# The expert weight of each tile loaded over ScalarE's queue instead of SyncE's, in a mixture-of-experts stage

### What is the reference?

```python
t = x.reshape(B * T, D)                      # 4096 tokens, D = 128
probs = softmax(t @ w_gate)                  # 8 experts
tw, ti = lax.top_k(probs, 2)
tw = tw / sum(tw)
for e in range(8):
    we = sum(where(ti == e, tw, 0.0))
    h = gelu(t @ w1[e] + b1[e]) @ w2[e] + b2[e]     # 128 -> 512 -> 128, float32
    out = out + we[:, None] * h
x = layernorm(x + h1 + out)
```

### Which lines change?

SP keeps only the tile's load. ACT waits for the tables, issues the weight loads of tiles 0 to 2, and then, after the four activations of tile n, reads the row number and issues the weight load of tile n + 3. The load waits for the same semaphore as before (the activations of the tile that last used the buffer). Ring sizes and everything on the other engines stay.

```diff
@@ SyncE
-            def load_weights(n, q):
-                row = sp.value_load(weight_row[0:1, bass.ds(n, 1)], min_val=0, max_val=(EXPERTS - 1) * P)
-
-                at_least(sp, act_t_done, n - UPW + 1)
-                sp.dma_start(w1_ring[q % UPW][:], w1_b1[bass.ds(row, P), :]).then_inc(w1_loaded[q % UPW], 16)
-
             def load_tile(n, q, r):
                 row = sp.value_load(row_i[0:1, bass.ds(n, 1)], min_val=0, max_val=EXPERTS * REGION + (SPARE - 1) * P)
 
                 at_least(sp, gated_done, n - GOT + 1)
                 at_least(sp, goes_done, n - GOT + 1)
                 sp.dma_start(got[q], sorted_dram[bass.ds(row, P), :]).then_inc(got_loaded[q], 16)
-                load_weights(n, q)
 
@@ ScalarE
-            def tile_act(n, q, r):
+            def load_weights(n, q):
+                row = a.value_load(weight_row[0:1, bass.ds(n, 1)], min_val=0, max_val=(EXPERTS - 1) * P)
+
+                at_least(a, act_t_done, n - UPW + 1)
+                a.dma_start(w1_ring[q % UPW][:], w1_b1[bass.ds(row, P), :]).then_inc(w1_loaded[q % UPW], 16)
+
+            def tile_act(n, q):
                 a.wait_ge(up_filled, n + 1)
                 at_least(a, down_filled, n - 1)
                 for c in range(HC):
...
-            run_tiles(a, tile_act, MOE_TILES)
+            def slot_of_act(n, q, r):
+                tile_act(n, q)
+                if not isinstance(n, int) or n + UPW - 1 < MOE_TILES:
+                    load_weights(n + UPW - 1, q + UPW - 1)
+
+            a.wait_ge(table_ready, 1)
+            for n in range(UPW - 1):
+                load_weights(n, n)
+            run_tiles(a, slot_of_act, MOE_TILES)
```

### Where does the old version spend its time?

The page is one execution under the profiler, slowest core; times in us unless marked ns, Lnnn a source line. Parts: engine busy times, 40 slices in busy tenths (PEclk is TensorE's granted clock), DMA queues, the critical chain, the costliest instruction groups (busy, mean ns, idle before and its releaser), DMA issues.

```text
span 646.5 us, 15551 instructions
## 1 busy us (share of the span) xinstructions
PE 505.0 (78%) x3821; PEld 389.1 (60%) x3822; DVE 422.7 (65%) x1454; ACT 368.1 (57%) x985; POOL 262.5 (41%) x386
## 2 busy tenths in 40 slices
PE   4266988899898989989898988338889999899700
PEld 2244766666576666656666655137787787788600
DVE  7445679888988988898898766623333334344366
ACT  3454776667677666767776747124444444444427
POOL 9200025235425523552553344413445454454641
PEclk9969899999999999999999979759989999999955
DMA  3287323312331331233133120045556556556394
GB/s 102 80 245 201 103 50 115 108 58 67 115 88 40 99 110 56 62 114 97 44 87 110 54 66 17 30 116 153 152 158 156 153 161 155 155 156 170 100 256 134
DMA packets 70946, 72.63 MB, mean 112 GB/s; under 512 B 8480, under 2 KB 57248, under 8 KB 70784
## 3 DMA queue, kind: packets, MB, share of 16 engines
q1 hardware_dynamic: 64608, 59.95, 34.5%
q0 software_dynamic: 4544, 9.39, 4.3%
q10 hardware_dynamic: 1760, 2.89, 1.5%
HBM read 47.61 MB, written 24.59 MB: 112 GB/s over the span
## 4 chain that ended last, share of the span: by engine, by line
PE 33%; SPq 17%; DVE 16%; issue 13%; ACT 9%; DMA 7%; POOL 2%; ACTq 1%; DVEq 0%; POOLq 0%
PE bank L701 7%; PE bank L734 7%; PE bank L720 5%; SPq L469 4%; SPq L463 4%; DVE row_max L1157 4%; ACT probs L970 4%; SPq L473 4%; SPq L466 4%; PE bank L672 3%; DVE max_parts L1173 2%; DMA key_pack<-spill 2%; PE bank L709 2%; DMA key_pack<-sorted_dram 2%; DVE stats L1087 2%
## 5 line engine op out<-in xcount | busy, mean ns | idle before, releaser
L1157 DVE TENSOR_REDUCE row_max<-bank 128x2 f32<-128x512 f32 x256 | 170.1, 682 | 44.8 <-PE bank L701 43.6
L970 ACT ACTIVATE probs<-bank 128x512 f32<-128x512 f32 x256 | 147.5, 601 | 18.1 <-PE bank L720 13.9
L1035 ACT ACTIVATE v_ext<-bank,w_ring 128x128 f32<-128x128 f32 x284 | 81.2, 368 | 104.8 <-PE bank L862 104.8
L701 PE MATMUL bank<-key_pack,query_pack 96*128 96x512 f32 x256 | 112.8, 453 | 28.3 <-DMA key_pack<-spill 14.6
L720 PE MATMUL bank<-query_pack,key_pack 128*128 128x256 f32 x512 | 115.6, 313 | 8.0 <-ACT query_pack L956 4.4
L619 POOL DMA_INDIRECT result_dram<-probs,goes_to x71 | 69.4, 977 | 101.2 <-DVE probs L1396 89.9
L588 POOL DMA_INDIRECT sorted_dram<-rows,place_i x64 | 64.3, 1005 | 109.1 <-DVE rows L1250 94.5
L720 PEld LDWEIGHTS bank<-query_pack,key_pack 128*128 128x128 f32 x512 | 89.2, 193 | 25.4 <-ACT probs L970 12.2
L701 PEld LDWEIGHTS bank<-key_pack,query_pack 96*128 96x128 f32 x256 | 48.6, 195 | 61.6 <-DVE row_max L1157 36.7
L870 PE MATMUL bank<-w_sb,v_ext 128*128 x568 | 81.9, 288 | 0.4 <-ACT v_ext L1035 0.4
L1387 DVE TENSOR_SCALAR got_t<-bank,ln_cols 128x128 f32<-128x128 f32 x71 | 29.1, 410 | 79.2 <-PE bank L855 79.2
(11 more groups left out here) (157 smaller groups left out, 765.7 us busy)
## 6 DMA issues: line engine op xcount, KB each, us to landing
w_ring<-w_b_dram SPq DMA_DIRECT2D x71, 258.0 KB, 2.7
spill<-qk_hi SPq DMA_DIRECT2D x32, 256.0 KB, 2.3
query_pack<-spill SPq DMA_DIRECT2D x16, 384.0 KB
key_pack<-spill SPq DMA_DIRECT2D x64, 96.0 KB
key_pack<-sorted_dram SPq DMA_DIRECT2D x71, 65.0 KB, 2.1
spill<-qk_lo SPq DMA_DIRECT2D x32, 128.0 KB, 2.0
probs<-result_dram SPq DMA_DIRECT2D x8, 256.0 KB, 5.2
x_all<-result_dram SPq DMA_DIRECT2D x8, 256.0 KB, 5.5
```

The costliest lines, as they stand in the source:

```text
L701: pe.matmul(score_bank[u % 2][:, :], query_pack[body.p][0:96, g, qt * P:(qt + 1) * P], key_pack[body.p][0:96, h:h + 2, :], start=True, sto ...
L970: a.activation(probs[:, GH * ((g + 1) % 2) + j, :, :], exp_bank[j % 2][:, :], ACT.Exp, scale=SCALE).then_inc(exp_done, 1)
L1035: last = a.activation(act_t[q % 2][:, c * P:(c + 1) * P], up_bank[q % 2][:, c * P:(c + 1) * P], ACT.Gelu_apprx_tanh, bias=w1_ring[q % UPW] ...
L1157: v.reduce_max(row_max[g % 2][:, qt, 2 * pair:2 * pair + 2], score_bank[u % 2][:, :].rearrange("p (h k) -> p h k", h=2), AX.X).then_inc(sc ...
```

### How long did it take before?

| | |
|---|---|
| median of 3 runs | 644.33 us (643.87 to 646.21) |
| profiled execution | 648.31 us, its span 646.5 us |
| first tile load issued (SP) | 426.59 us |
| first upward matmul (L862) | 431.54 us |
| first Gelu (L1035) | 433.49 us |
| TensorE matmuls and transposes, 480 to 600 us | 828 (17 a tile) |
| TensorE busy, same stretch | 109.36 of 120 us |
| ScalarE busy, same stretch | 55.43 of 120 us |
| granted TensorE clock, same stretch | 0.96 at the least to 1.00 |
| share of the chain of waits, 500 to 535 us: SP's lines | L469 16.5%, L463 14.8%, L466 14.0%, L473 12.1% |
| the same: issue (nothing visible waited for) | 24.3% |
| DMA engines busy, 480 to 600 us | 0.58 to 0.60 |
| one DMA issue on SP | 0.34 us |

### Did it help?

Faster: a run takes 6.1% less time than it did.

The changed kernel takes 606.12 us (median of 4 runs, 603.76 to 607.78), the kernel before, run beside it, 644.97 us (4 runs, 643.87 to 646.21). The ratio is 0.9387, 95% interval 0.9352 to 0.9422: 38.9 us less, where about 3 us less had been predicted. The profiled execution has a span of 605.4 us against 646.5 us.

The account below looks back on a forecast made before the run. SP's instructions were taken to bound the tile loop at 2.39 us, with ACT next at 2.43 us. Gains of about 1.7 us in the loop and 1.8 us at the start, summed as about -3 us, gave 641.5 us; range 634 to 650 us.

Parts of the forecast that it names:

- SP as the pacemaker: Expert stage: SP's own instructions set the pace, 2.39 us a tile; the change halves that to about 1.2 us.
- ACT's turn as a sum: Hardware loop: 1.14 us of Gelu plus 1.19 us weight half plus about 0.1 us makes ACT the pacemaker at 2.43 us.
- the start: Before the first upward matmul: weights no longer queue behind tiles, so it follows the first evacuated tile, gaining 1.8 us.
- the favourable case: On ACT, the register read overlaps with the last activation, TensorE's floor of 2.30 us is nearly reached: 634 us.
- TensorE's floor: Expert stage: 2.30 us a tile between two transposes with no gap, leaving 0.16 us a tile to gain.
- The tiles outside the hardware loop: Expert stage: gain of some 0.03 us counted over 56 looped tiles only, about 1.7 us; none given for other tiles.
- The way to the slower side: ACT's turn gets a 1.28 us half and full-price waits, 2.6 us a tile: 649 us; slower by over 0.5%: 0.26.
- The prediction's two gains: About 1.7 us over 56 looped tiles and 1.8 us at the start, together given as about -3 us.

### Why was the prediction wrong?

**The main cause.** Before the change SP's own instructions set the pace of the 71 tiles: two reads of a row number into a register and two DMA issues, 2.39 us and more a tile, with 0.3 us of waiting in 160 us. The change takes half of them off SP, and the engine that takes them over runs them beside its activations, so that they lengthen no other engine's turn. The pace falls from 2.46 to 1.93 us a tile, to what TensorE needs, and (2.46 - 1.93) x 71 = 38 us of the 38.9 us measured. What shows it: with the weight's load left on SP's queue and only its register read taken out, the kernel took 608.43 us where the kernel before took 646.32; with the weight on ACT's queue but on SP a half turn that serves nothing (a register read and the issue of a 512-byte load for each tile), it took 659.18 us. Eight weight buffers in place of four changed nothing (ratio 0.9986), so neither a shared queue nor a wait for buffers was the cost.

**SP as the pacemaker: right.** The prediction read from the chain of waits that SP bound the loop, that the change would halve its turn, and that SP would leave the path. All three hold; SP's own work is about 1.3 us a tile, and it now waits a third of the loop, 39.5 of 120 us, for free tile buffers.

**ACT's turn as a sum: wrong, and this is the step that failed.** The prediction added the weight's half, 1.19 us, and 0.1 us for waits to the 1.14 us of the activations, and so made ACT the new pacemaker at 2.43 us. The half was sized rightly: ACT's read and issue take about 1.2 us. But they don't stand behind the activations. In the trace after, the read starts at 504.5 us and the issue at 505.28 us, while the four activations run from 504.41 to 505.55 us; the issue is over at 505.62, so 0.07 us sticks out. With one wait that forces them behind the activations' end, the same kernel took 640.63 us at a turn of 2.38 us and a pace of 2.42 us: close to the predicted 641.5 us and 2.43 us. The pace is what the sum gives for work in series. The total agrees partly by luck: the loop's 56 tiles took 5.9 us less than in the kernel before (136.69 against 142.59 us), where 1.7 us was forecast, and the start didn't give its 1.8 us. So the overlap alone accounts for about 34.5 us. That is a kernel's program order read as an order in time: an activation is handed over, and the queue goes on with instructions that don't need its result. The Trainium skill, "Advanced Engine Details and Errata", section "Sequencer and Instruction Queues", describes this: the sequencer pushes an engine's data instructions into a queue, and starts control instructions in its own microcode. These traces agree: they show the two side by side on ACT, with a read at 504.5 us and an issue at 505.28 us before the activations' end at 505.55 us.

An overlap of the read was named as the favourable case, with 634 us, so even with it the forecast would have been 28 us too high. The reason is in the next two points.

**TensorE's floor: wrong.** 2.30 us was read between two transposes of the kernel before, the later of which has no idle time in its row. But a matmul's end is modelled, and the tail of a group (505.41 + 1.06 = 506.47) covered a wait before the transpose at 506.49. The starts of TensorE's weight loads (PEld) in the same turn show it, and their row does list idle time:

```profile
504.42 0.97 PEld L870 LDWEIGHTS bank<-w_sb,v_ext 128*128 128x128 f32 x8
505.31 0.97 PEld L862 LDWEIGHTS bank<-got_t,w_ring 128*128 128x128 f32 x8
506.49 0.14 PEld L855 LDWEIGHTS bank<-ident,key_pack 128*128 128x128 f32 x1 [0.21 <-issue]
```

A full group takes 505.31 - 504.42 = 0.89 us from start to start; the one after it took 1.18 us, 0.29 us of that waiting. By the times the wait was for the tile: its load was issued at 504.34 us, 2.15 us before the transpose, and the next three transposes too start 2.0 to 2.2 us after their tile's issue. And the transpose was followed by its group after 0.23 us, where 0.11 us is enough. 0.11 + 0.89 + 0.89 = 1.89 us is the floor. The kernel before reaches it itself, after the two late tiles, when tiles lie ready:

```profile
478.07 0.14 PEld L855 LDWEIGHTS bank<-ident,key_pack 128*128 128x128 f32 x1
...
479.97 0.14 PEld L855 LDWEIGHTS bank<-ident,key_pack 128*128 128x128 f32 x1
...
481.87 0.14 PEld L855 LDWEIGHTS bank<-ident,key_pack 128*128 128x128 f32 x1
```

These are 1.90 us apart, and so are most turns of the kernel after. The room was 2.46 - 1.90 = 0.56 us a tile and not 0.16, of which 0.53 was gained.

**The tiles outside the hardware loop: left at nothing.** The prediction counted a gain for 56 of the 71 tiles and gave no reason for the others. The first eight turns gained 3.6 us and the last six 2.2 us.

**The start: 1.8 us predicted, 0.3 us measured.** The weights do come first now: ACT issues the first one at 420.55 us, 2.2 us before the first tile load. And the first upward matmul follows the first transpose after 1.39 us where it took 2.91 us, 1.5 us less, about as forecast. But that transpose now starts 426.41 - 422.78 = 3.63 us after the tile's load is issued, where it was 428.63 - 426.59 = 2.04 us before, and this takes all of it back: from the first tile load to the first upward matmul it is 5.02 us, and was 4.95. Three weight loads of 258 KB were issued just ahead of the tile's. That they delay its landing wasn't tried by itself, but all the traces with them ahead have the long time (3.63, 3.31 with a wait put on ACT, 3.38 with the spare half turn on SP), and the kernel without the row read, where the tile comes first, has 2.05 us.

**The way to the slower side** (2.6 us a tile, 649 us) rested on the same sum and fell with it. Even in series, behind the activations' end, ACT's turn was 2.38 us and not 2.6.

**The arithmetic.** The prediction's two gains, 1.7 and 1.8 us, add up to 3.5 us and not 3; and 2.6 us a tile is 0.14 us over 2.46, not 0.12, which makes about 650 us of the 649. Neither slip bears on the outcome.

### What carries over to other kernels?

When the chain of waits runs from one queue instruction of an engine to the next, the pace is the time of the register reads and DMA issues on that queue; here, taking a read out (0.47 us a tile) or moving half of them to another engine (0.53 us) paid until TensorE's floor was near. Moved behind an engine's data work they need not add to its turn: here the queue ran them while that work was still going, and one wait for its end undid it. Read TensorE's floor from start to start of weight loads in an uninterrupted run, as a sum of parts (0.11 + 0.89 + 0.89), and not from a row that merely lists no idle time.

### What did the runs show that was not expected?

- ACT's register read (0.30 us in the median) and DMA issue (0.34 us) ran beside its activations; in series with them the same work cost 34.5 us over the kernel.
- The DMA engines had room: with the loop faster they moved 201 to 207 GB/s at a share of 0.72 to 0.76, against 155 to 162 GB/s at 0.58 to 0.60 before. The median landing of a tile load in the loop rose from 2.1 to 2.5 us, and TensorE didn't wait for it: the loads ran ahead in the eight buffers.
- The read of the tile's row on SP took 0.45 us in the kernel with a spare half turn and 0.27 us in the others. The cause is open.
